# Attends of row tiles 0 to 5 as 64x64 fp32 quadrant matmuls, two tiles at once, in a graph attention kernel with residual and layer norm

## The diff under test

Row tiles 0 to 5 are attended in pairs. The rows of two tiles are loaded and stored so that tile t's first half (partitions 0 to 63) holds a graph of the even tile of the pair and its second half one of the odd tile: rows tile 2p holds the first graph of tiles 2p and 2p+1, rows tile 2p+1 the second. A pair is four fp32 matmuls of 64 contraction rows and 64 output partitions, one for each quadrant of the array, into two PSUM banks. The pairs of C11 stand after P7's chunks 0 and 2, those of C21 after P4's chunk 2 and P5's chunk 0, that of C22 after P5's chunk 3, and that of C12 inside P3's chunk 2. Only the C22 attends of tiles 6 and 7 are still three passes over parts; the other high and low parts are no longer made. The order of VectorE's, ScalarE's and GpSimd's work in the last part is changed with it.

```diff
@@ -127,8 +127,8 @@
         adj_int = place("adj_int", [P, ROW_TILES, NODES], i32, area[4] + 6 * KIB)
         edge = place("edge", [P, ROW_TILES, NODES], f32, area[4] + 6 * KIB)
 
-        V_SLOTS = 6
-        attn_part = place("attn_part", [P, 2, ROW_TILES, P], f32r, 0)
+        V_SLOTS = 2
+        attn_part = place("attn_part", [P, 2, 2, P], f32r, 0)
         v_part = place("v_part", [P, V_SLOTS, 2, H], f32r, 8 * KIB)
 
         row_at = [region[REGION[V][b]] for b in (LOW12, S2, A21, A22)]
@@ -218,15 +218,12 @@
             return ATTENDS.index((b, t))
 
 
-        SPLITS = [(b, t) for b in (C11, C21, C22) for t in range(T)]
-
-        def split_free(eng, n):
-
-            if n >= V_SLOTS:
-                eng.wait_ge(attended, attend_place(*SPLITS[n - V_SLOTS]) + 1)
+        SPLITS = [(C22, 2), (C22, 3)]
+
+        PAIRED_ROWS = 6
 
         def attend_bank(e):
-            return 5 + e % 3
+            return 4 + e % 4 if e < 2 * T else 5 + (e - 2 * T) % 3
 
         def attend_rows(b, t):
 
@@ -280,14 +277,22 @@
             for pair, k in enumerate((P2, P6, P7, P4)):
                 sp.wait_ge(prod_done, done(V, k))
                 for t in (2 * pair, 2 * pair + 1):
-                    sp.dma_start(rows[t][:, :], x[t]).then_inc(rows_loaded[t], 16)
+                    if t < PAIRED_ROWS:
+                        for part in range(2):
+                            sp.dma_start(rows[t][GRAPHS[part], :], x[2 * pair + part, GRAPHS[t % 2], :]).then_inc(rows_loaded[t], 16)
+                    else:
+                        sp.dma_start(rows[t][:, :], x[t]).then_inc(rows_loaded[t], 16)
             for t in range(LAST):
                 sp.wait_ge(normed, t + 1)
-                sp.dma_start(out[t], rows[t][:, :]).then_inc(rows_stored, 16)
+                if t < PAIRED_ROWS:
+                    for part in range(2):
+                        sp.dma_start(out[t // 2 * 2 + part, GRAPHS[t % 2], :], rows[t][GRAPHS[part], :]).then_inc(rows_stored, 16)
+                else:
+                    sp.dma_start(out[t], rows[t][:, :]).then_inc(rows_stored, 16)
 
             sp.wait_ge(half_normed, 1)
             sp.dma_start(out[LAST, :, :H], rows[LAST][:, :H]).then_inc(rows_stored, 16)
-            sp.wait_ge(rows_stored, 16 * (ROW_TILES + 1))
+            sp.wait_ge(rows_stored, 16 * (ROW_TILES + 1 + PAIRED_ROWS))
 
         @block.tensor
         def _(pe):
@@ -335,22 +340,37 @@
                                                     skip_group_check=True)
                 step.then_inc(scored, 1)
 
+            def attend_pair(b, t):
+
+                e = attend_place(b, t)
+                if e == 0:
+                    pe.wait_ge(c11_ready, chunks(V))
+                    pe.wait_ge(attn_ready, 2)
+                elif e < 2 * T:
+                    pe.wait_ge(added, e + 1 - 3)
+                else:
+                    pe.wait_ge(added, e + 1 - 2)
+                if b != C11:
+                    pe.wait_ge({C21: c21_ready, C22: c22_ready, C12: c12_ready}[b], chunks(V, t + 1))
+                tile = attend_rows(b, t)[0]
+                for g, rows_of in enumerate(GRAPHS):
+                    for part, cols_of in enumerate(GRAPHS):
+                        step = nc.tensor.matmul(psum[cols_of, attend_bank(e + g), :], attn[rows_of, tile + part, rows_of],
+                                                v_block[b][rows_of, t + part, :], start=True, stop=True)
+                    step.then_inc(attended, 1)
+
             def attend(b, t, half=None):
                 e = attend_place(b, t) + (half or 0)
                 cols = slice(0, H) if half is None else HALVES[half]
-                if e == 0:
-
-                    pe.wait_ge(c11_ready, chunks(V))
-                if e >= 3:
-
-                    pe.wait_ge(added, e - 2)
+                pe.wait_ge(added, e - 2)
                 tile = attend_rows(b, t)[0]
                 if b != C12:
                     n = SPLITS.index((b, t))
                     pe.wait_ge(attn_lo_made, 1)
                     pe.wait_ge(v_lo_made, n + 1)
                     for ap, vp in PASSES:
-                        step = nc.tensor.matmul(psum[:, attend_bank(e), :], attn_part[:, ap, tile, :], v_part[:, n % V_SLOTS, vp, :],
+                        step = nc.tensor.matmul(psum[:, attend_bank(e), :], attn_part[:, ap, tile - PAIRED_ROWS, :],
+                                                v_part[:, n % V_SLOTS, vp, :],
                                                 start=(ap, vp) == PASSES[0], stop=(ap, vp) == PASSES[-1])
                 else:
                     if half == 0:
@@ -383,8 +403,8 @@
                     step = passes(V, P3, o, c, psum[:, bank, :], False, c == C - 1, True)
                     if c == 1 and o < 2:
                         attend(C22, o + 2)
-                    if c == 2 and o > 0:
-                        attend(C12, o - 1)
+                    if c == 1 and o == 2:
+                        attend_pair(C12, 0)
                 step.then_inc(prod_done, 1)
 
 
@@ -455,6 +475,7 @@
                     elif (w, k, o) == (V, P5, C - 1):
 
                         pe.wait_ge(c11_ready, chunks(V))
+                        pe.wait_ge(added, attend_place(C21, 0) + 1)
                         halves_of_last(P5, True)
                     else:
                         product(w, k, o, bank, k in (P1, P2, P5))
@@ -474,12 +495,14 @@
                         pe.wait_ge(c12_ready, chunks(Q))
                         score_block(C12, False, True)
 
-                    if (w, k) == (V, P7):
-                        attend(C11, o)
-                    elif (w, k) == (V, P4) and o >= 2:
-                        attend(C21, o - 2)
-                    elif (w, k) == (V, P5):
-                        attend(*((C21, o + 2) if o < 2 else (C22, o - 2)))
+                    if (w, k) == (V, P7) and o % 2 == 0:
+                        attend_pair(C11, o)
+                    elif (w, k, o) == (V, P4, 2):
+                        attend_pair(C21, 0)
+                    elif (w, k, o) == (V, P5, 0):
+                        attend_pair(C21, 2)
+                    elif (w, k, o) == (V, P5, C - 1):
+                        attend_pair(C22, 0)
 
         @block.scalar
         def _(act):
@@ -529,8 +552,7 @@
             def high_v(b, t):
 
                 n = SPLITS.index((b, t))
-                split_free(act, n)
-                act.wait_ge({C11: c11_ready, C21: c21_ready, C22: c22_ready}[b], chunks(V, t))
+                act.wait_ge(c22_ready, chunks(V, t))
                 copy(v_part[:, n % V_SLOTS, HI, :], v_block[b][:, t, :]).then_inc(v_hi_made, 1)
 
             def copy_chunks(w, k, b, copied):
@@ -538,8 +560,6 @@
                 for o in range(C):
                     act.wait_ge(prod_done, done(w, k, o))
                     copy(result[w][b][:, o, :], psum[:, chain_bank(w, o), :]).then_inc(copied, 1)
-                    if (w, b) == (V, C21):
-                        high_v(C21, o)
 
             def normalise(t):
                 act.wait_ge(shift_ready, t + 1)
@@ -571,14 +591,11 @@
                     if w == V:
                         act.wait_ge(attn_ready, 2)
                         act.wait_ge(prod_done, done(V, P2))
-                        copy(attn_part[:, HI, :, :], attn[:, :, :]).then_inc(attn_hi_made, 1)
+                        copy(attn_part[:, HI, :, :], attn[:, PAIRED_ROWS:, :]).then_inc(attn_hi_made, 1)
 
                     if w > K:
                         act.wait_ge(scored, 1 if w == Q else 4)
                     copy_chunks(w, P6, C12, u2_copied)
-                    if w == V:
-                        for t in range(T):
-                            high_v(C11, t)
                 elif k == P7:
                     if w == K:
 
@@ -589,8 +606,9 @@
 
 
             for t in range(T):
-                high_v(C22, t)
                 normalise(t)
+                if t >= 2:
+                    high_v(C22, t)
             for t in range(T, ROW_TILES):
                 normalise(t)
             act.wait_ge(normed, ROW_TILES)
@@ -725,7 +743,7 @@
             def residual_add(b, t):
                 tile, r, _ = attend_rows(b, t)
                 e = attend_place(b, t)
-                dve.wait_ge(rows_loaded[tile], 16)
+                dve.wait_ge(rows_loaded[tile], 32 if tile < PAIRED_ROWS else 16)
                 dve.wait_ge(attended, e + 1)
                 add(r, psum[:, attend_bank(e), :], r).then_inc(added, 1)
 
@@ -835,35 +853,38 @@
                     add_block(w, C12)
 
 
-            for t in range(2):
+            add_chunk(V, C22, 0)
+            for t in range(T):
                 residual_add(C21, t)
+            add_chunk(V, C22, 1)
+            low_w(V, P3)
+            for t in range(T):
                 row_stats(C21, t)
                 variance(t)
-            for t in range(T):
-                add_chunk(V, C22, t)
-                shift_rows(t)
-                b, u = (C21, t + 2) if t < 2 else (C22, t - 2)
```

(37 more changed lines are left out.)

## The program it belongs to

```python
output = jnp.einsum('bni,io->bno', feature, weight)
q = jnp.einsum('bni,io->bno', feature, wq)
k = jnp.einsum('bni,io->bno', feature, wk)
alpha = jnp.einsum('bno,bmo->bnm', q, k)
alpha = jnp.maximum(alpha, 0.0) * (graph != 0).astype(alpha.dtype)
alpha = jax.nn.softmax(alpha, axis=1)
attended = jnp.einsum('bnm,bmo->bno', alpha, output)
# the layer's result, with x = feature:
x = layernorm(x + attended)      # over the last axis, eps 1e-5
```

## The kernel as it stood

| | |
|---|---|
| time, median of 3 runs | 271.58 us (271.05 to 273.07) |
| the profiled execution's own time | 270.74 us |
| its span, slowest core | 268.9 us (267.3 to 268.9 over the 8 cores) |
| granted TensorE clock | 0.992 to 0.997 of full speed |
| TensorE busy | 260.1 us, 97% of the span |
| VectorE busy | 156.2 us, 58% |
| ScalarE busy | 100.1 us, 37% |
| GpSimd busy | 28.7 us, 11% |
| the chain that ended last | TensorE 92%, DMA 4%, all else 4% |

### One profiled run, no edit

How to read it: one execution, slowest core, us unless ns; L and a number is a source line. 1 busy time by engine, 2 the same in 40 slices (tenths; PEclk the granted TensorE clock), 3 DMA queues, 4 the chain that set the end, 5 groups by cost and what they waited for, 6 DMA issues and landing times.

```text
span 268.9 us, 3259 instructions; the slowest of 8 cores (267.3 to 268.9 us)
## 1 busy us (share of the span) xinstructions
PE 260.1 (97%) x1366; PEld 214.2 (80%) x1366; DVE 156.2 (58%) x171; ACT 100.1 (37%) x114; POOL 28.7 (11%) x28
## 2 busy tenths in 40 slices
PE   8899999999999999999999999999999999999990
PEld 6788888888888888888888888888888888888760
DVE  0455999994618849533031454287673526688682
ACT  1548035563654202224244020315054444555033
POOL 0000000000000000000000100000051803466020
PEclk9999999999999999999999999999999999999997
DMA  6999940040422630004041313003141313423116
GB/s 88 232 332 348 373 189 0 2 156 1 156 50 110 200 112 0 2 0 143 16 156 30 128 44 154 0 2 94 62 156 17 141 33 123 155 115 135 67 78 236
DMA packets 5774, 29.83 MB, mean 111 GB/s; under 512 B 640, under 2 KB 640, under 8 KB 3456
## 3 DMA queue, kind: packets, MB, share of 16 engines
q1 hardware_dynamic: 5616, 29.36, 32.3%
q10 hardware_dynamic: 144, 0.26, 0.3%
HBM read 25.43 MB, written 4.19 MB: 110 GB/s over the span
## 4 chain that ended last, share of the span: by engine, by line
PE 92%; DMA 4%; issue 1%; DVE 1%; ACT 1%; POOLq 0%; POOL 0%; SPq 0%; DVEq 0%
PE psum L305 85%; DMA x_raw<-x_t 4%; PE psum L353 3%; PE psum L332 3%; PE psum L360 1%; DVE v_c L602 0%; ACT rows L547 0%; ACT x_op L487 0%; DVE stats L738 0%; POOLq L52 0%; POOL rstd L914 0%; SPq L250 0%; DVE shift L755 0%; DVE var_eps L750 0%; DVE mean_var L748 0%
## 5 line engine op out<-in xcount | busy, mean ns | idle before, releaser
L305 PE MATMUL psum<-x_op,w_hi 128*128 128x512 f32 x448 | 138.4, 390 | 0.7 <-ACT x_op L487 0.7
L305 PEld LDWEIGHTS psum<-x_op,w_hi 128*128 128x128 f32 x448 | 83.8, 188 | 18.5 <-ACT x_op L487 1.1
L605 DVE TENSOR_TENSOR w_lo<-w_raw,w_hi 128x2048 fp32r<-128x2048 f32 (+1 forms) x21 | 41.9, 2008 | 52.2 <-ACT w_hi L487 51.9
L305 PE MATMUL psum<-w_hi,x_op 128*128 128x512 f32 (+1 forms) x240 | 71.2, 380 | 0.0
L305 PE MATMUL psum<-x_op,w_lo 128*128 128x512 f32 x176 | 68.5, 389 | 0.0
L487 ACT ACTIVATE w_hi<-w_raw 128x2048 fp32r<-128x2048 f32 (+1 forms) x26 | 38.9, 1515 | 68.5 <-PE psum L305 40.9
L305 PEld LDWEIGHTS psum<-w_hi,x_op 128*128 128x128 f32 x240 | 44.1, 188 | 9.6 <-issue 1.4
L305 PE MATMUL psum<-w_lo,x_op 128*128 128x512 f32 (+1 forms) x120 | 45.0, 375 | 0.0
L305 PEld LDWEIGHTS psum<-x_op,w_lo 128*128 128x128 f32 x176 | 33.0, 188 | 6.9
L305 PEld LDWEIGHTS psum<-w_lo,x_op 128*128 128x128 f32 x120 | 22.6, 188 | 4.1
L605 DVE TENSOR_TENSOR w_raw<-w_raw,w_raw 128x2048 f32<-128x2048 f32 x9 | 20.6, 2284 | 0.1
(11 more groups left out here) (57 smaller groups left out, 175.5 us busy)
## 6 DMA issues: line engine op xcount, KB each, us to landing
w_raw<-w_q SPq DMA_DIRECT2D x5, 1024.0 KB, 5.6
w_raw<-w_v SPq DMA_DIRECT2D x5, 1024.0 KB, 5.9
w_raw<-w_k SPq DMA_DIRECT2D x4, 1024.0 KB, 16.9
rows<-x SPq DMA_DIRECT2D x8, 512.0 KB, 4.6
out<-rows SPq DMA_DIRECT2D x7, 512.0 KB, 2.7
x_raw<-x_t SPq DMA_DIRECT2D x2, 1024.0 KB, 20.7
w_raw<-w_k SPq DMA_DIRECT2D x2, 512.0 KB, 8.7
x_raw<-x_t SPq DMA_DIRECT2D x2, 512.0 KB, 11.2
```

Source lines behind the costliest of these rows:

```text
L305: step = nc.tensor.matmul(dst[:, cols], left, right, start=first and (wp, xp) == PASSES[0], stop=last and (wp, xp) == PASSES[-1], skip_gro ...
L605: return nc.vector.tensor_tensor(dst, a, b, ALU.subtract)
```

## Measured

Slower: a run takes 2.0% more time than it did.

The changed kernel took 276.47 us (median of 6 runs, 276.22 to 278.04), the kernel before 271.20 us beside it; the ratio is 1.0199, 95% interval 1.0159 to 1.0239. It is slower by 5.3 us. Times and ratios here leave out the executions, of whatever kernel, in which the cores of a die ran some per cent longer at a lower granted clock.

What follows compares the result with a forecast made beforehand. The prediction took TensorE, 97% busy, to bound the kernel where the change acts. Dear pairs, 5 + 3.4 us, gave about 280; cheap pairs, -2.4 + 4.4, about 273.5; it predicted 279 us, range 272.3 to 282.

Steps and rivals of the forecast that it cites:

- Dear pairs: C11, C21, C22 and C12 quadrant matmuls on TensorE: strict order, 2.15 us a pair, 5 us more in all; six in ten.
- cheap pairs: Same quadrant matmuls: all four quadrants run together, 0.86 us a pair, -2.4 us on TensorE, total about 273.5 us.
- The late split: C22 tiles 2 and 3: high part made after normalising row tile 2; TensorE waits 3.6 or 2.5 us, plus 0.5.
- adds and statistics bunched in the tail: Kernel's tail: its adds and statistics, bunched up, give 0.4 us more.
- the branch that the forecast followed: Whole kernel: Dear pairs, 5 us, plus 3.4 us of waits and tail, about 280 us.

## Afterwards

### Why the prediction was right on the outcome and wrong on its main cause

The forecast was 279 us in a range of 272.3 to 282, and slower; the kernel took 276.47 us against 271.20 before, ratio 1.0199 (1.0159 to 1.0239). **The main cause is the place that ScalarE's queue now gives to the high part of C22's tile 2, behind three normalises: with the high part of tile 2 made ahead of them and that of tile 3 one place earlier, and all else as changed, the kernel took 272.55 us, 3.9 of the 5.3 us less (ratio 1.0063, 1.0047 to 1.0080).** The rest came from the stores: with whole 512 KB stores besides, which put the rows of the paired tiles in another order, it took 270.92 us, 1.6 us less again, ratio 1.0011 (0.9991 to 1.0031) to the kernel before.

Point by point:

- **Dear pairs, wrong.** The likelier case had each quadrant's second record wait for its own first, in strict order, so that a pair of attends takes five steps of 0.43 us, 2.15 us, and six pairs 5 us more than what they replace. The trace has eight records, 0.61 us each, within 1.09 us, and eight weight loads within 0.21 us: all four quadrants ran together. A pair with its surroundings costs 1.26 us, six 7.6 us against 8.5. The step that failed was to read the score blocks (33 ns for a record that scales to 54) as bearing out either order and then to choose the worse. The forecast of 279 stood on this term; its other branch, cheap pairs, gave 273.5, 3 us too little.
- **The late split, right in kind, its length partly by luck.** The forecast said that the high part of tile 2 would come late, behind normalises and statistics, and that TensorE would wait 3.6 us with cheap pairs and 0.5 at the next tile. Measured: 3.0 us on every core, and at the next tile 0.2 on the cores at full clock and nothing on the others. But the path that it summed was another: an add, the low part, four tiles' statistics, a second add, two normalises, then the high and the low part. The trace has two tiles' statistics and three normalises on the chain (3.50 us), 11.0 us from the first add to the end of the low part. The forecast's own terms (8.4, 2.4, 0.6 and 1.3) add up to 12.7 us and not to the 11.6 that it gave, and would have made the wait 4.7 us.
- **What the wait did to the clock, left out.** After the 3.0 us without work five of the eight cores were granted a lower clock (0.57 to 0.77 of full speed over the next 4.0 us, a mix of the 1.2 and the 2.4 GHz level), and at 1.2 GHz a step of three passes took 1.28 us instead of 0.69. The stretch from this attend to the next took 5.11 us on such a core and 3.87 on one at full clock, 1.2 us more. With the splits early, the wait went and the clock stayed full there on all eight cores, with the quadrant matmuls unchanged: the wait was the cause, not the 64x64 matmuls.
- **The end, too small.** The forecast had 0.4 us for adds and statistics bunched in the tail. That was about right (TensorE's last two attends wait 0.19 and 0.32 us, where before one of them waited 0.17). But the diff also splits each store of tiles 0 to 5 into two of 64 partitions, and the forecast gave that nothing. A 256 KB half of 64 partitions took 3.7 us to land, a whole 512 KB tile 2.7, and the same 2.10 MB took 1.3 times the DMA engines' time. Tiles 4 and 5 are attended as the last pair, so their halves still move when the last store is issued: from there to the end of the span took 4.8 us instead of 3.2. With whole stores that was 3.05 us and the time 1.6 us less; with the stores of tiles 4 and 5 left out, 2.9 us and again 1.6 less. Half-tile stores in the kernel before cost only 0.6 us (ratio 1.0021, 1.0008 to 1.0034), and the changed order with whole stores left the end at 3.05 us. So the full cost takes both, the shape and the changed kernel's order; that the part of the order that counts is tiles 4 and 5 coming late (the first 6.0 us ahead of the last store where it was 7.5) is argued from the traces. The Trainium skill, "SBUF — State Buffer", section "Door 1: The DMA port swizzle", says that bandwidth depends on how many of the 16 ports a transfer's partitions reach, that bit 6 of the partition number picks one port of each two, and that partitions 0 to 63 alone reach half of them. The landing times agree in direction: two 256 KB stores over 128 partitions, issued 0.4 us apart, landed in 2.1 to 3.1 us, so the size alone is not it. That it is the ports, no run here shows. Nor was a single store of 128 partitions tried that puts a pair's rows where they belong.
- **Where the gain of the quadrants went.** Their 1.0 us on TensorE (six pairs in 7.6 us where 8.5 stood) is real, but with the splits early and the stores whole the kernel is no faster than before. It is given back in waits that the trace shows with the early splits: 0.52 us at the second split attend, 0.17 at the last pair, 0.18 and 0.32 at the last two attends, 1.2 us in all, where the kernel before has one wait of 0.17. From the first attend to the last this kernel has 53.2 us against 52.9 before (core 4 of each profile). Against two plain 128x128 fp32 matmuls for each pair the quadrants do gain: with those in their place, besides the early splits, the kernel took 275.7 us, 3.1 us more than with quadrants.
- **The sum.** In the profile of a core at low clock, from the first attend to the last: 57.0 us after, 52.9 before. The rest, 1.6 us less what start and runs vary by, is the last store. In the branch that the forecast followed, the pairs were put 5 us above what they replace and came out 1 us below, 6 us too much; clock and stores, 1.2 and 1.6 us, were put at nothing, 2.8 us too little. The two errors partly hid each other, and that the time fell within the range is in good part luck.

### What to carry to other kernels

When work is taken from a side engine, its remaining pieces still stand in a strict queue: ask for each piece what the instruction ahead of it waits for, and put what the bottleneck waits for ahead of what only the output waits for. A wait of a few microseconds on TensorE may cost more than its length, since the clock can be lower after it (here 1.2 us on top of 3.0, on five cores of eight); count the steps behind it too. And when rows are permuted to suit the array, count the transfers: halves of a tile are not half price (3.7 us to land against 2.7 for the whole), and here they cost 1.6 us where they were still moving at the last store, 0.6 in the kernel before.

### What the runs showed of the hardware that was not expected

- Four 64x64 fp32 matmuls of 512 columns, eight records in all, ran in 1.02 us of the chain, little more than the 0.86 us of one 128x128 fp32 matmul; a change between 64x64 and 128x128 cost some 0.1 us at each side.
- The same 3.0 us wait lowered the granted clock behind it on five cores (0.57 to 0.77 over the next 4.0 us) and not on three (1.00). What set them apart was not tried.
- Storing 64 partitions (256 KB) took 3.7 us to land where 128 partitions (512 KB) took 2.7, with the same queue and the same 4 KB rows. 256 KB over 128 partitions, in rows of 2 KB, took 2.1 to 3.1 us.
